# Count stage of a graph network kernel: four bank offsets and the wait value of a quad are loaded into five registers with one instruction

**Profiler page.** One profiled execution on the slowest core, in us unless ns is written; L12 is line 12 of the kernel. 1 busy time (PEld: TensorE's weight loads), 2 busy tenths in 40 slices (PEclk: granted clock), 3 DMA queues, 4 the chain that ended last, 5 costly groups with the idle time before them and its releaser, 6 DMA issues.

```text
span 7262.5 us, 77731 instructions
## 1 busy us (share of the span) xinstructions
PE 4010.0 (55%) x17488; PEld 2642.6 (36%) x17489; DVE 2929.3 (40%) x6280; ACT 1026.8 (14%) x2109; POOL 3774.9 (52%) x3824
## 2 busy tenths in 40 slices
PE   2666989966776775666666024444435503444443
PEld 1222445535555552344444013333324502333332
DVE  5665021056666666311111342222247852222225
ACT  0333001013333331122222000000002100000001
POOL 3000000027777770377777447777755736777772
PEclk8555999989999997777777555555556655555555
DMA  3000000011111210000000111111110011111110
GB/s 56 0 0 0 1 10 1 1 54 50 50 51 50 52 51 15 11 3 3 3 3 3 58 55 50 49 49 50 49 33 11 2 38 54 50 49 50 50 49 27
DMA packets 172092, 225.33 MB, mean 31 GB/s; under 512 B 105214, under 2 KB 126590, under 8 KB 169963
## 3 DMA queue, kind: packets, MB, share of 16 engines
q0 software_dynamic: 123024, 175.62, 10.5%
q1 hardware_dynamic: 48986, 48.61, 2.2%
HBM read 199.32 MB, written 24.64 MB: 31 GB/s over the span
## 4 chain that ended last, share of the span: by engine, by line
POOL 32%; PE 24%; issue 20%; DVE 12%; DMA 9%; DVEq 2%; ACT 1%; POOLq 0%; SPq 0%; ACTq 0%
POOL rings L465 29%; PE ps L654 8%; DMA rings<-tab,idx_ring 8%; PE ps L618 6%; PE ps L645 5%; DVE mem L1387 2%; DVE rings L1365 2%; PE ps L553 1%; POOL gat L465 1%; PE ps L579 1%; DVE mem L1593 1%; POOL mem L465 1%; DVE idx_ring L1319 1%; DVEq L1492 1%; DVE mem L1389 1%
## 5 line engine op out<-in xcount | busy, mean ns | idle before, releaser
L465 POOL DMA_INDIRECT rings<-tab,idx_ring x2496 | 2510.9, 1006 | 890.9 <-issue 711.0
L618 PE MATMUL ps<-rings 128*128 128x128 f32 x3328 | 905.2, 446 | 1325.7 <-DVE rings L1365 1312.7
L465 POOL DMA_INDIRECT rings<-asrc,idx_ring x1066 | 1014.0, 951 | 701.8 <-issue 322.5
L618 PEld LDWEIGHTS ps<-rings 128*128 128x128 f32 x3328 | 749.9, 326 | 1480.9 <-issue 1480.9
L1365 DVE TENSOR_TENSOR rings<-rings,mem 128x512 f32<-128x512 f32 x416 | 290.2, 698 | 1101.9 <-DMA rings<-tab,idx_ring 1101.9
L465 POOL DMA_INDIRECT mem<-in_ea_rows,item_i x7 | 6.6, 947 | 1386.1 <-DVEq L1430 1384.3
L800 PE MATMUL ps<-mem,rings 128*128 128x256 f32 x1664 | 459.8, 424 | 334.1 <-DVE mem L1488 226.9
L654 PE MATMUL ps<-mem 128*128 128x512 fp8e4 (+1 forms) x3150 | 619.5, 359 | 19.4 <-ACT mem L1011 15.5
L645 PE MATMUL ps<-mem,rings 128*128 128x400 bf16 x1008 | 381.7, 526 | 179.2 <-issue 176.3
L800 PEld LDWEIGHTS ps<-mem,rings 128*128 128x128 f32 x1664 | 329.8, 209 | 409.0 <-issue 365.6
L856 PE MATMUL ps<-mem,weights 128*128 128x416 f32 x496 | 304.3, 705 | 297.5 <-DVE mem L1558 293.2
(11 more groups left out here) (332 smaller groups left out, 5177.9 us busy)
## 6 DMA issues: line engine op xcount, KB each, us to landing
rings<-tab,idx_ring POOLq DMA_INDIRECT x2496
rings<-asrc,idx_ring POOLq DMA_INDIRECT x1066
mem<-in_ea10T SPq DMA_DIRECT2D x832, 5.0 KB
run<-mem SPq DMA_DIRECT2D x4, 1612.0 KB, 5.2
mem<-seg_d SPq DMA_DIRECT2D x2, 3224.0 KB, 10.2
mem<-nodevec_d SPq DMA_DIRECT2D x3, 1600.0 KB, 6.8
tab<-mem SPq DMA_DIRECT2D x3, 1600.0 KB, 6.2
seg_d<-mem SPq DMA_DIRECT2D x1, 3224.0 KB, 9.1
```

Of the source, the lines that this page charges most:

```text
L465: pool.indirect_dma_start(dst, None, table, bass.IndirectOffsetOnAxis(index, 0)).then_inc(S(sem), 16)
L618: return pe.matmul(ps[:, bass.ds(place, P)], hot[:, u * P:(u + 1) * P], rows[:, u * P:(u + 1) * P], start=False, stop=False, skip_group_ch ...
```

**Starting point.**

| what | value |
|---|---|
| median of three runs | 7271.56 us (7270.97 to 7284.07) |
| profiled execution, its own time | 7264.36 us |
| span of the profiled execution | 7262.5 us |
| mean granted TensorE clock over the span | 0.679 |
| busy: PE, VectorE, ScalarE, GpSimd | 4010.0, 2929.3, 1026.8, 3774.9 us |
| matmuls of the count loop (L645) | 1008, 381.7 us, 526 ns mean |
| share of L645's matmuls in the chain of work that ended last | 5% |

**Reference program.**

```python
src, dst = edge_index                      # 103125 edges, 3125 nodes
agg = segment_sum(h[src], dst, num_segments=3125)          # six such sums
x = layernorm(x + gnn(agg, ...))
...
```

**Change tried.** Before, one 32-bit word per quad holds the wait value from bit 21 up and four bank offsets in fields of three bits; TensorE shifts and masks it apart. After, five words per quad lie side by side in SBUF, four bank offsets ready for use and the wait value; one call loads all five into registers, and the runtime range check of the loaded value is left out. The preparation on VectorE is shortened to match, and the words move to another place in SBUF.

```diff
-        count_quad = gat[0:1, 320:320 + SBLK * P // GROUP].bitcast(I32)
+        count_quad = G[5][0:1, 1300:1300 + SBLK * P // GROUP * (GROUP + 1)].bitcast(I32)
...
                     for g in range(QUADS):
-                        word = pe.value_load(count_quad[0:1, bass.ds(i * QUADS + g, 1)], min_val=1 << 21, max_val=PAIRS << 21 | 0x1FFFFF)
-                        pe.wait_ge(S("count_zeroed"), word >> 21)
+                        _, slots = nc.values_load_multi_w_load_instructions(
+                            count_quad[0:1, bass.ds((i * QUADS + g) * (GROUP + 1), GROUP + 1)], engines=(pe.engine,),
+                            min_val=0, max_val=7 * 512,
+                            skip_runtime_bounds_check_because="the banks are masked to three bits and the waits lie in 1 to PAIRS")
+                        pe.wait_ge(S("count_zeroed"), slots[GROUP] & 127)
                         pe.wait_ge(S("count_ready"), i * QUADS + (g + 1))
                         for j in range(GROUP):
                             u = g * GROUP + j
-                            bank = (word >> (3 * j)) & 0xE00
-                            last = pe.matmul(ps[:, bass.ds(bank, KEYS)], cut(low_hot[:, g * GROUP * P:(g + 1) * GROUP * P], GROUP)[:, :, j],
+                            last = pe.matmul(ps[:, bass.ds(slots[j], KEYS)], cut(low_hot[:, g * GROUP * P:(g + 1) * GROUP * P], GROUP)[:, :, j],
                                              key_hot[:, u * KEYS:(u + 1) * KEYS], start=False, stop=False,
                                              skip_group_check=True)
...
-            bank, word = sub_q_i, cut(sub_q_i, GROUP)
+            word = cut(sub_q_i, GROUP)
             link(vec.tensor_copy(sub_q_i, ps[0:1, 1024:1024 + SBLK * P]))
-            link(vec.tensor_scalar(count_quad, word[:, :, GROUP - 1], 1, None, ALU.arith_shift_right))
-            link(vec.tensor_scalar(count_quad, count_quad, 1, None, ALU.add))
-            link(vec.tensor_scalar(count_quad, count_quad, 21, None, ALU.logical_shift_left))
-            link(vec.tensor_scalar(bank, bank, 7, None, ALU.bitwise_and))
-            for j in range(GROUP):
-                link(vec.tensor_scalar(word[:, :, j], word[:, :, j], 9 + 3 * j, None, ALU.logical_shift_left))
-                last = vec.tensor_tensor(count_quad, count_quad, word[:, :, j], ALU.bitwise_or)
-                link(last)
+            quad = cut(count_quad, GROUP + 1)
+            link(vec.tensor_scalar(quad[:, :, GROUP], word[:, :, GROUP - 1], 1, None, ALU.arith_shift_right))
+            link(vec.tensor_scalar(quad[:, :, GROUP], quad[:, :, GROUP], 1, None, ALU.add))
+            link(vec.tensor_scalar(quad[:, :, 0:GROUP], word, 7, 9, ALU.bitwise_and, ALU.logical_shift_left))
```

**Forecast.** TensorE's instruction sequence was taken to bound the count loop: 0.42 us a quad saved, less 0.07 us for the larger load, leaves 0.35 us, or 88 us over 252 quads; forecast 7185 us against 7271.56 us before, range 7130 to 7245 us.

**After the run.** Change in run time: -0.63%.

| | before | after |
|---|---|---|
| median of four runs each, same chip | 7277.82 us (7270.97 to 7285.85) | 7231.16 us (7230.37 to 7235.41) |
| profiled execution, its own time | 7264.36 us | 7230.37 us |
| span of the profiled execution | 7262.5 us | 7228.5 us |
| count loop, first matmul's start to last matmul's end | 560.8 us | 511.1 us |
| the same, per quad (252 quads) | 2.225 us | 2.028 us |

The ratio of the times is 0.9937, 95% interval 0.9919 to 0.9954: the kernel became faster by 46.7 us, a little over half of the 86.6 us that were forecast. The count loop is 49.7 us shorter, so its gain reached the end within the scatter of the runs.

What follows compares the result with a forecast made beforehand.

Steps and rivals of the forecast that it cites:

- seven shifts and masks, out: In TensorE's sequence, per quad of the count loop: seven 36 ns instructions go, saving 0.25 us at bare durations.
- range check and assert, out: In TensorE's sequence, per quad: the loaded word's check goes, 151 + 18 ns by the rows.
- four more registers in the load: Per quad, the 302 ns load fills five registers, not one; no row prices this, 0.07 us allowed as an estimate.
- TensorE's instruction sequence sets the pace of the count loop: Count loop, 2.23 us a quad: PE's idle time ends in "issue"; VectorE, 1.36 us of work a quad, waits for PE.
- gaps: Between instructions of TensorE's sequence: would add some to the 0.42 us a quad saved at bare durations; no figure given.
- The two reserves: Count loop: part of the 151 ns check may stay as waiting; lower-clock matmuls, 1.52 us records, may keep weight loads apart.
- The way that the forecast named to a slower kernel: Count-loop load: 302 ns for each register adds 1.2 us a quad against 0.42 saved, 7470 us; slower by over 0.2%: 0.07.
- The shorter preparation on VectorE: VectorE's preparation: what it saves is off the path, since VectorE then waits for gathered rows.
- The loop's gain reached the end: End of the count stage: it releases all that follows, so the loop's gain, 88 us, should reach the end whole.

**Why the kernel became faster by 47 us, and not by the 87 us forecast.**

The main cause, first: the change takes 0.96 us a quad out of TensorE's instruction sequence and puts 0.77 us back. It stores the five words of a quad 20 bytes apart, so three loads in four start off a multiple of 16 bytes and are paid by the word, 1.24 us where the single word took 0.30; the fourth starts on one and takes 0.59. With every quad on a multiple of 32 bytes and nothing else different in what is loaded, the loads take 0.58 us, the loop 383 us instead of 511, and the kernel 0.9755 of the time before (7094 us) instead of 0.9937 (7231 us).

| per quad, us | forecast | measured |
|---|---|---|
| seven shifts and masks, out | 0.25 | 7 x 0.097 = 0.68 |
| range check and assert, out | 0.17 | 0.281 |
| four more registers in the load | +0.07 | (3 x 0.934 + 0.286)/4 = +0.77 |
| net | -0.35 | -0.19 by these terms; the loop showed 2.225 - 2.028 = -0.197 |
| times 252 | -88 us | -48 us; the loop showed -49.7 us |

- That TensorE's instruction sequence sets the pace of the count loop was right. Where only the range check left it, the loop went from 561 to 490 us; no matmul and no work of VectorE in the loop was touched.
- The step that failed is the price of the load. The forecast allowed 0.07 us for four more registers, about two short register instructions, which no row of the profile showed. Measured: 0.93 us off a multiple of 16 bytes (1.236 - 0.302), 0.29 us on one, 0.77 us on average over a turn, eleven times the allowance. The Trainium skill, page "Runtime: NRT & Kernel Launch", section "Instruction fetch mechanics", gives TENSOR_LOAD about 200 ns per register, in bulk too, where it speaks of the loads that the runtime adds to a kernel. Off a multiple of 16 bytes the loads from SBUF here come near it (234 ns per further word); on one they don't, with 0.35 us for four words together.
- The saving was undersized as well, and this hid part of the error. The forecast took the rows' bare durations, 0.42 us, and said without a figure that gaps would add some; 0.96 us went. The trace records a register instruction with 36 ns and starts the next one 97 ns after it; taking the check and its assert out, 169 ns by their rows, shortened the quad by 281 ns. The Trainium skill, page "Perfetto Trace Analysis", section "Sequencer-only Instruction (DRAIN, etc)", says that the profile shows only the execution of such an instruction, without what precedes and follows it; the trace agrees, with 36 of 97 ns.
- That the time still came out faster, and at 7231 us within the 7130 to 7245 us forecast, is luck: 0.54 us a quad more saved and 0.70 us more paid than forecast nearly cancel. With the load's real price and the forecast's saving the sum would have been 252 x 0.35 = 88 us slower.
- The two reserves that the forecast named, a check that partly waits for the loaded value and matmuls too slow at the lower clock, were none. The check's 151 ns held no wait for the loaded value: taking it and its assert out alone saved 281 ns, more than their rows. And the matmuls at the lower clock didn't hold the sequence back: after the change the load of the next quad began at 405.67 us while the last matmul of the quad ahead ran until 406.70 us.
- The way that the forecast named to a slower kernel, the whole 302 ns for each register, was the right mechanism at too high a price: 234 ns, and that only off a multiple of 16 bytes. Even so the 0.96 us saved outweighs it.
- The shorter preparation on VectorE gained nothing, as said: VectorE then waited 21.4 us instead of 15.1 us for gathered rows, and the count loop began at 145.6 us instead of 142.4. From run to run that start lay between 137.7 and 156.1 us, which is scatter outside the loop.
- The loop's gain reached the end: 49.7 us there, 46.7 us in all. It did so in each variant: 71 and 75 us without the check, 178 and 181 us with aligned quads, 214 and 204 us with four aligned words a quad, 243 and 235 us with one load of twenty words a turn, the last from a loop of 318 us that VectorE alone bounds.

**What to carry to other kernels.**

When an engine's idle time ends in "issue", count the instructions of its sequencer from start to start in the timeline; their rows understate them (36 ns shown, 97 ns paid). A load of several registers cost 0.35 us for four words from a multiple of 16 bytes and 0.25 us for each four more, and 0.234 us for each further word from elsewhere, so lay tables of offsets out in groups of four, or load a whole turn's at once. Price an instruction that the profile has no row of by bounds before building a sum on it: here the bound from the nearest row, 0.30 us a register, would have put no gain at all within the range.

**What the runs showed of the hardware that was not expected.**

- A load of three words (0.78 us) is dearer than one of four (0.35 us), both from a multiple of 16 bytes, and one of six (0.83 us) than one of eight (0.60 us).
- TensorE's granted clock in the count loop differed with the pace of the sequence, at the same 1,008 matmuls: 0.53 of full speed at 2.23 us a quad, 0.59 at 2.03 us, 0.61 at 1.94 us, 1.00 (2.4 GHz) at 1.52 and 1.38 us, but 0.92 at 1.26 us. The matmuls' recorded busy time fell from 382 to 219 us. At the lower level the matmuls of a quad started 0.334 us apart in the kernel after the change, 1.33 us for four, so it did not bind the loops of 1.94 us and longer. Whether the loop of 1.26 us needs the higher level, and what raised it, was not tried.
